# GNN layers, edge passes 0 and 1: the features behind the tile's sums, the transposes a tile later, DVE's step last

## The diff under test

In passes 0 and 1 PE does the features of a tile's step behind that tile's sums. In pass 1 it then does the transposes of the step of the tile before; those of a batch's last step fall behind the sums of the batch's last tile, ahead of the dense work. DVE builds the next tile's one-hots first, then takes the tile's sums, and does the step last.

```diff
 # DVE, pass 0
                 for a in range(UT):
                     t, hb, a7 = i * UT + a, a // B7, a % B7
                     at = i * (2 * N0 + 4) + hb * N0 + a // 4
+                    if a + 1 < UT:
+                        ga = hots(s, N0, i, a + 1, ga, 0, build(s, a + 1, dcol))
+                    sums_out(s, t, a, D3)
                     if a7 in AT:
                         n = hb * NS + AT.index(a7)
                         st, h = i * (2 * NS) + n, n % 2
...
-                    if a + 1 < UT:
-                        ga = hots(s, N0, i, a + 1, ga, 0, build(s, a + 1, dcol))
-                    sums_out(s, t, a, D3)
                     if a7 == B7 - 1:
 # DVE, pass 1
+                    if a7 < B7 - 1:
+                        ga = hots(s1, N1, i, a + 1, ga, 0, build(s1, a + 1, dcol))
+                    sums_out(s1, t, a, F3)
                     if a7 in AT:
...
                         V.tensor_tensor(xe, eh, pm[h], ALU.mult).then_inc(b_xe, 1)
-
-                    if a7 < B7 - 1:
-                        ga = hots(s1, N1, i, a + 1, ga, 0, build(s1, a + 1, dcol))
-                    sums_out(s1, t, a, F3)
                     if a7 == B7 - 1:
 # PE, pass 0
                     hb, a7 = a // B7, a % B7
+                    ga = tile_sums(0, i, a, ga, 0, summing(q[0], a, D3))
                     if a7 in AT:
...
                         features(n % 2).then_inc(f_mm, 1)
-                    ga = tile_sums(0, i, a, ga, 0, summing(q[0], a, D3))
 # PE, pass 1
                     hb, a7 = a // B7, a % B7
+                    ga = tile_sums(1, i, a, ga, 0, summing(s1, a, F3))
                     if a7 in AT:
...
                         features(h).then_inc(b_mm, 1)
-                    ga = tile_sums(1, i, a, ga, 0, summing(s1, a, F3))
-                    if a7 in AT:
-                        pe.wait_ge(b_xe, st + 1)
+                    if a7 - 1 in AT:
+
+                        n = hb * NS + AT.index(a7 - 1)
+                        h = n % 2
+                        pe.wait_ge(b_xe, i * (2 * NS) + (n + 1))
                         for j in range(NB):
-                            u = hb * U1 + AT.index(a7) * NB + j
+                            u = hb * U1 + AT.index(a7 - 1) * NB + j
```

## What the kernel has to compute

```python
def layer0(h, W, src, dst):
    return segment_sum((h * W)[src], dst)                      # pass 0

def layer1(x, src, dst, W1_l, b1, W1_r, W2_l, b2, W2_r):       # sage(x) = mean of x[src] @ Wl.T + b + x @ Wr.T
    h = relu(sage(x, W1_l, b1, W1_r))                          # pass 1
    return sage(h, W2_l, b2, W2_r)                             # pass 2

def layer2(h, edge_h, src, dst, W_fc, W_fcr, loop_W):          # pass 3
    z, eh = h @ W_fc.T, edge_h @ W_fcr.T
    m = segment_max(eh, dst)
    ex = exp(eh - m[dst])
    alpha = ex / segment_sum(ex, dst)[dst]
    return relu(where(deg > 0, segment_sum(alpha * (z[src] + eh), dst) + z @ loop_W, z))

def layer3(x, src, dst, W, b):
    return segment_sum(x[src] @ W.T + b, dst) / max(deg, 1)    # pass 4
# around each: x = x + layer(relu(layernorm(x)), ...)
```

## Where the time went without the edit

| | |
|---|---|
| time, median of 3 runs | 10949.77 us (10948.95 to 10958.43) |
| the profiled execution | 10953.55 us, span 10951.5 us |
| POOL busy | 8181.2 us (75%) |
| PE busy | 3909.8 us (36%) |
| DVE busy | 3851.2 us (35%) |
| ACT busy | 477.0 us (4%) |
| chain that ended last | POOL 72%, issue 24%, DVE 2%, DMA 1%, PE 1% |
| mean granted clock of PE | 0.617 of full speed |

### Profiler output for the unedited kernel

The page is one execution under the profiler, slowest core; times in us unless marked ns, Lnnn a source line. Parts: engine busy times, 40 slices in busy tenths (PEclk is TensorE's granted clock), DMA queues, the critical chain, the costliest instruction groups (busy, mean ns, idle before and its releaser), DMA issues.

```text
span 10951.5 us, 84170 instructions
## 1 busy us (share of the span) xinstructions
PE 3909.8 (36%) x18630; PEld 3012.0 (28%) x18631; DVE 3851.2 (35%) x4123; ACT 477.0 (4%) x740; POOL 8181.2 (75%) x8343
## 2 busy tenths in 40 slices
PE   1333333334444444322222223555555532222222
PEld 1212112223333333211111113554555521111111
DVE  4333333344443444354444432333333321222221
ACT  0000000011111111000000000000000000000000
POOL 4777777777777777777777777777777767777777
PEclk7656666666676666555555555777777755555555
DMA  4434334344454544312333312332333311111111
GB/s 104 112 108 114 101 107 111 108 136 145 150 155 139 159 151 135 94 39 55 60 64 62 63 40 60 81 81 77 83 81 81 81 45 42 42 42 42 42 42 40
DMA packets 712145, 951.31 MB, mean 87 GB/s; under 512 B 289362, under 2 KB 504402, under 8 KB 709598
## 3 DMA queue, kind: packets, MB, share of 16 engines
q0 software_dynamic: 266240, 385.62, 15.4%
q10 hardware_dynamic: 208528, 441.95, 13.4%
q1 hardware_dynamic: 237075, 120.64, 3.8%
HBM read 737.19 MB, written 206.15 MB: 86 GB/s over the span
## 4 chain that ended last, share of the span: by engine, by line
POOL 72%; issue 24%; DVE 2%; DMA 1%; PE 1%; SPq 0%; DVEq 0%; ACT 0%; POOLq 0%; ACTq 0%
POOL flat L284 72%; DMA flat<-table,stage 1%; DMA table<-flat 0%; PE pair L928 0%; PE flip L1016 0%; PE flip L1022 0%; DVE flat L581 0%; DVE flat L580 0%; SPq L299 0%; DVE flat L420 0%; DVEq L216 0%; PE flip L1010 0%; DVE flat L383 0%; DVE flat L385 0%; DVE flat L378 0%
## 5 line engine op out<-in xcount | busy, mean ns | idle before, releaser
L284 POOL DMA_INDIRECT flat<-table,stage x8320 | 8176.6, 983 | 2752.9 <-issue 2529.3
L928 PE MATMUL pair<-flat 128*128 x9760 | 1612.7, 340 | 5671.1 <-SPq L336 5202.9
L928 PEld LDWEIGHTS pair<-flat 128*128 x9760 | 1173.9, 132 | 6155.9 <-issue 6092.7
L1082 PE MATMUL pair<-flat 128*128 x4880 | 1162.5, 409 | 940.5 <-DVE flat L688 938.5
L420 DVE TENSOR_TENSOR flat<-fixed,dcol 128x1024 f32 x915 | 1078.0, 1217 | 1184.8 <-PE pair L928 1047.3
L1082 PEld LDWEIGHTS pair<-flat 128*128 128x128 f32 x4880 | 1082.6, 248 | 1014.4 <-issue 1011.3
L462 DVE TENSOR_REDUCE batch<-pair 128x65 f32<-128x195 f32 (+1 forms) x392 | 140.3, 358 | 2917.1 <-PE pair L953 2917.1
L420 DVE TENSOR_TENSOR flat<-fixed,flat 128x1024 f32 x305 | 362.3, 1220 | 734.3 <-PE pair L928 675.4
L671 DVE TENSOR_TENSOR flat<-flat (+1 forms) x208 | 143.8, 691 | 1260.5 <-SPq L336 1260.5
L942 PE MATMUL wide<-flat,wbd 128*128 128x512 f32 x840 | 534.7, 788 | 132.6 <-DMA flat<-gate_d 98.1
L688 DVE TENSOR_TENSOR flat<-fixed,dcol 128x512 f32<-128x512 f32 x610 | 392.5, 682 | 40.2 <-DVE fixed L413 20.0
(11 more groups left out here) (142 smaller groups left out, 1807.9 us busy)
## 6 DMA issues: line engine op xcount, KB each, us to landing
flat<-table,stage POOLq DMA_INDIRECT x8320
flat<-in_ea ACTq DMA_DIRECT2D x140, 768.0 KB, 7.6
ex_d<-flat ACTq DMA_DIRECT2D x140, 768.0 KB
flat<-ex_d SPq DMA_DIRECT2D x208, 512.0 KB
flat<-gate_d ACTq DMA_DIRECT2D x280, 192.0 KB, 9.4
pm_d<-flat ACTq DMA_DIRECT2D x70, 768.0 KB, 4.3
flat<-pm_d ACTq DMA_DIRECT2D x70, 768.0 KB, 9.9
sort_d<-flat ACTq DMA_DIRECT2D x14, 1024.0 KB, 4.0
```

The costliest lines, as they stand in the source:

```text
L284: pool.indirect_dma_start(out=to_row, out_offset=None, in_=tables[p], in_offset=bass.IndirectOffsetOnAxis(ap=stage[:, st, c:c + 1].bitcast ...
L928: mm = M(bank[a % 2][:, 0:width], flat[:, ds(at_one[k], P * 2)].bitcast(bf16), flat[:, ds(at_row[k], TW * 2)].bitcast(bf16)[:, 0:width], s ...
L1082: mm = M(bank[a % 2][:, 0:F3], ohf[not first][:, k, :], exr[:, ds(g % XR, 1), k, :].rearrange("p o c -> p (o c)"), start=first and k == 0, ...
```

## Timing with the edit

The kernel needs nearly the same time, 0.23% more.

| | before | after |
|---|---|---|
| median of 20 runs each | 10950.27 us | 10975.96 us |
| lowest and highest | 10945.07, 10958.43 | 10970.94, 10984.58 |
| ratio after to before | | 1.0023, 95% interval 1.0016 to 1.0030 |
| span of the profiled execution | 10951.5 us | 10968.4 us |
| pass 1, first gather to the first gather of pass 2 | 2287.81 us | 2307.90 us |

The kernel is 25.7 us slower by the medians; the two profiled executions lie 16.9 us apart. In them all of the loss lies in pass 1, which is 20.1 us longer. From GpSimd's first gather to the first one of pass 1 it took 2110.36 us before (124.27 to 2234.63) and 2107.41 us after (122.60 to 2230.01); from pass 2 on 6429.1 and 6430.5 us.

The account below looks back on a forecast made before the run. GpSimd's 8320 gathers, 983 ns each, were taken to bound the kernel. A 19 us loss at turns' ends less some 4 us from rephased scans gave 15 us more: 10966 us, range 10946 to 10989.

Parts of the forecast that it names:

- Its sum, 15 us: Whole kernel: 19 us lost by late transposes at turns' ends, less some 4 us from scans in another phase.
- So it can act only where GpSimd waits for somebody else: Gathers unchanged in number; in pass 1 GpSimd waits 17.2 us in 8 waits for PE's sums to free a slot.
- 2.7 us more: Turn's end, pass 1: transposes between sums and dense work free ACT at 10 3547.3 instead of by 3544.6.
- in full, at six turns and at the end of the pass: Pass 1: GpSimd already waits there, so the 2.7 us delay shows fully, 7 x 2.7 = 19 us.
- 19 us: Pass 1: predicted loss from late transposes, 2.7 us at each of six turns and at the pass's end.
- some 4 us: First step of each batch scans behind sums; another phase may save a fraction of a microsecond in 14 places.
- In the middle of a turn PE has slack: Pass 1, away from turns' ends: PE loses nothing by the change.
- Pass 0 ... stays as it is: Pass 0 has no transposes, so no change was expected there.
- the other side: Scans hold up gathers 1 us less in each of 70 steps, dense work's delay vanishes in the branch: 10880 us.

## Looking back

### Why the prediction was right in its range and its direction, and wrong in where the time goes

The change moves, in the first two edge passes, the features of a step behind the tile's sums, the transposes a tile later, and DVE's step to the end. It made the kernel 25.7 us slower (10950.27 to 10975.96 us, ratio 1.0023, 1.0016 to 1.0030). The forecast was 10966 us, within 10946 to 10989; what it held likeliest, a change within 0.2%, was just missed on the slower side (0.235%; it gave slower by over 0.2% a chance of 0.30). Its sum, 15 us on top of 10949.8, is 10965 us and not 10966; nothing hangs on that.

**The main cause of the loss is where the loads of the next step now fall.** ACT issues them in program order behind the copies of a step's transposes out of PSUM. With the transposes a tile later, the loads for the next batch's first step (some 1.9 MB) start during the last gathers of a batch's last tile instead of a tile before. While that last group lands, the DMA engines are 81 to 91% busy instead of 16 to 18%, and the landing takes 5.4 us in the mean instead of 2.4. GpSimd, which already waited at the end of each turn for a ring slot, waits longer. With these loads cut to 64 of 1536 columns and nothing else changed, the changed kernel took 10951.3 us, the landing 2.5 us, and the waits of pass 1 fell from 43.6 to 27.1 us; the same cut in the kernel before left it at 10946.0 us, 1.8 us from its time beside it. Of 25.7 us between the two kernels 5.3 are left when both have the small loads (10951.3 less 10946.0), so about 20 are the loads'. By pass 1 of one trace each it is 12.3 of 20.1 us, and by GpSimd's waits for PE 18.8 of 26.4 us. All three put the loads first; their share is not known closer than that. The 5.3 us left are no more than what the late transposes alone cost in the kernel before (12 us), so that no third cause is needed.

**"So it can act only where GpSimd waits for somebody else": right.** The gathers' busy time hardly moved (8176.6 to 8168.8 us in the whole program); the waits for PE in pass 1 rose by 26.4 us, from 17.2 to 43.6, and they stand at the turns' ends.

**"2.7 us more" for the transposes between the last sums and the dense work, "in full, at six turns and at the end of the pass": the step that was oversized.** The 2.7 us itself was right: ACT begins the dense work 6.7 us behind the sums in the mean of six turns, not 4.1. It does not arrive in full. PE had done little there before, and now does 4.8 us of transposes just ahead, in which the granted clock rises from 0.50 to 0.98. So the next products (four instructions, two of 512 and two of 384 columns) took 1.74 us at a granted clock of 1.00, not 2.9 us at 0.59; here are these stretches before and after, in the table by stretch (the clock is the third number from the end):

```profile
3545.30:3548.30 3.00, 2.94 (x5) 1.23 (x5) 0.00 (x0) 1.14 (x2) 2.39 (x3) 0.59 0.19 49
```

```profile
3555.70:3557.50 1.80, 1.74 (x4) 0.68 (x4) 0.00 (x0) 0.90 (x2) 1.24 (x2) 1.00 1.04 399
```

So the clock stood at the lower of its two levels (1.2 and 2.4 GHz) for most of this stretch before, and at the upper one after. At DVE's addition behind the dense work 1.5 us were left, and at the next turn's first sums 1.1 us. The last 0.4 us of this is chance: DVE's way round the loop took 13.3 us in the mean instead of 13.7, and from one turn to the next it varies from 12.4 to 15.2 us. With the late transposes alone, put into the kernel before, the six waits rose by 6.0 us in sum and the one at the pass's end not at all. That is 6 us in place of 19. The kernel so changed was 12 us slower by the medians (10960.95 against 10949.01), within an interval of 2 to 23 us, and its pass 1 was 9.5 us longer; so the time alone would not rule out 19 us, but the waits do.

**What the prediction did not have at all: the loads.** It followed PE and DVE past the moved lines, but not ACT, whose program is not in the diff and whose order hangs on them. What it left out is the larger part of the loss. An oversized term and a missing one made up for each other in part, so that the range held is partly luck.

**The scans in another phase, "some 4 us" in return: the right direction, not settled.** GpSimd's busy time in pass 1 fell by 6.0 us (1741.6 to 1735.6 us). But this sum also varied with edits that leave the scans alone (1745.4 us with the late transposes alone, 1739.0 us with the small loads in the kernel before). Over all traces it was 1739.0 to 1745.4 us in the three kernels with the old order and 1733.9 to 1740.4 us in the five with the new one, so no more than the sign can be read from it.

**"In the middle of a turn PE has slack" and "Pass 0 ... stays as it is": right.** Beside the six long waits at the turns' ends pass 1 has seven others after the change, of 0.3 us each; pass 0 took 2110.4 and 2107.4 us.

**No benefit came from the other side.** DVE's late step did not shorten any wait of GpSimd. Its own waits for exp even rose, from 173.1 to 441.8 us in sum. At the fourth turn's end DVE has subtracted at 3529.6 us, and ACT starts exp only at 3538.0 us: it first copies the transposes of the step before, then issues that step's stores (3532.6) and the next loads (3533.5 to 3537.9). This costs nothing where DVE has slack. It costs at once where something is made to hang on it: with the last transposes put ahead of the last tile's sums, PE waited 9.4 us for DVE's product, and the kernel took 10978.3 us.

**Open.** Putting the loads behind the dense work brought the landing back to 2.5 us, but not the time (10972.6 us): DVE's way round the loop's end grew from 13.3 to 16.9 us while the DMA engines were 97% busy. It consists of two stretches without an instruction, and at all six ends of all eight traces each of them ends 1.2 to 1.7 us after an 8 KB packet on the DMA engines' instruction queue. So it is very likely a fetch of instructions that the loads delay, though no run varied this alone. No place for these loads was found that costs nothing.

### What to carry to other kernels

When a diff moves a producer, follow every engine that waits for it, above all a DMA issuer that is not in the diff: a later signal means later transfers, and the question is what lands at that time on the path that sets the end. To price a suspected collision of transfers, keep each instruction and cut only the bytes, in both kernels. Moving the transfer instead can just find the next thing to collide with.

### What the runs showed of the hardware that was not expected

- A gathered group of 1024 rows landed 2.35 to 2.47 us after the start of its last gather with the DMA engines 16 to 18% busy, and 4.7 to 6.0 us after it with them 81 to 91% busy. GpSimd's own issue rate did not change (0.94 us and 0.30 us between).
- A loop's turn on DVE is not a constant: 12.4 to 15.2 us from the addition of the dense result to its first instruction of the next turn in the kernel before, 15.8 to 18.5 us with the loads of two steps in flight. The two stretches in it without an instruction end 1.2 to 1.7 us after a packet of the instruction queue, in all 96 cases.
- A scan with all operands in SBUF holds up the gather beside it: in pass 1, with 70 such scans of 3.4 us, 73 of 1664 gathers took over 1.2 us, most of them 3 to 4 us. In pass 0, where the scan reads `eh` from PSUM, none of the 191 gathers that began beside a scan took over 0.96 us. It is not the scan as such: of 288 gathers in pass 1 that began beside the one-hots' comparison (L420, one input in PSUM) none took over 0.96 us either, and in pass 0 those that began beside the split's subtraction (L454, both inputs in SBUF) took 1.20 to 1.22 us, all 13. A gather held up by a scan ends 0.75 us after the scan in the median. These rows agree with the Trainium skill, "SBUF — State Buffer", section "Who interferes with whom": a DVE instruction with two SBUF inputs contends with a GpSimd instruction that reads SBUF. Here a scan started in the kernel before; the gather that began 0.11 us behind it took 4.04 us (timeline: start us, us, engine, line, operation, tiles):

```profile
3568.61 3.40 DVE L527 TENSOR_TENSOR_SCAN flat<-flat,carry 128x1536 f32<-128x1536 bf16 x1
```
